# Order tables dealt anew and repeated waits left out in a fused attention and MLP block

### What is the reference?

```python
h = layernorm(x) * (1 + ca) + sa
q, k, v = split(layernorm_affine(h) @ wqkv_l, 3)
light = softmax(window(q) @ look_around(k).T * scale) @ look_around(v) @ wo_l
iq, ikv = top256(h @ rt_q), top256(h @ rt_kv)
hq, (hk, hv) = rms(h[iq]) @ wq_h, split(rms(h[ikv]) @ wkv_h, 2)
heavy = zeros.at[iq].set(softmax(hq @ hk.T * scale) @ hv @ wo_h)
x = x + ga * (light + heavy)
h = layernorm(x) * (1 + cb) + sb
y = square(relu(h @ W_fc.T)) @ W_proj.T
x = x + gb * (spike_count_of_5_steps(y) / 5)
```

### What was edited?

All three tables are dealt anew: most stages and units stay in their phase or move by one, and change places within it. In the last batch the second MLP product is given out in halves (`Y0`, `Y1`) where it was whole (`YA`). In the first and last batch, some phases now form the scores ahead of the product with the values; in the loop the same three phases as before do.

```diff
 PHASES = [
-    ["copy_out", "normalize", "copy_pT", "minimum", "gather", ("HT", 0), "exp0", ("K", 1), "exp1", ("HT", 1),
-     ("V", 3), "invert"],
-    ["copy_pT", "exp0", "normalize", "copy_out", "minimum", ("HO", 0), ("LO", 3), "stats1a", "invert",
-     ("HO", 1), "rstd1", "exp1", "stats1b"],
+    ["copy_out", "normalize", "minimum", "copy_pT", ("HT", 0), "exp0", ("K", 1), ("HT", 1), ("V", 3), "exp1",
+     "invert"],
+    ["copy_pT", "copy_out", ("LO", 3), "normalize", "minimum", "stats1a", ("HO", 0), ("HO", 1), "invert",
+     "exp0", "exp1", "gather", "stats1b"],
...
-    ["copy_out", "normalize", ("Y0", 6), ("Y1", 6), "minimum", "exp0", "exp1", "copy_pT", ("LO", 0),
-     ("NV", 2), ("NK", 0), "pick0", ("FD", 7), "invert"],
+    ["copy_out", "normalize", ("Y0", 6), ("FD", 7), ("Y1", 6), "minimum", "exp0", ("LO", 0), "copy_pT",
+     ("NV", 2), "invert", "exp1", ("NK", 0)],
...
 FIRST_PHASES = [
...
-    ["normalize", "copy_pT", "copy_out", "minimum", ("HV", 0), "exp0", ("HK", 1), "exp1", "spots1", "pick0",
-     "norm2", "invert"],
+    ["normalize", "copy_pT", "copy_out", "minimum", ("HV", 0), "norm_rows", "pick0", "exp0", "exp1", "spots1",
+     ("HK", 1), "invert", "norm2"],
...
 LAST_PHASES = [
...
-    ["normalize", "copy_pT", "copy_out", "minimum", ("FC", 2), "exp0", ("YA", 1), "exp1", ("FD", 2),
-     ("FC", 3), ("FD", 3), ("Q", 2), ("Q", 3), ("YA", 2), ("K", 3), "invert"],
+    ["copy_out", "copy_pT", "normalize", ("Y0", 1), ("Q", 2), ("FC", 2), "minimum", "exp0", ("Q", 3),
+     ("FC", 3), ("FD", 2), "exp1", ("Y1", 1), ("Y0", 2), ("K", 3), "invert"],
...
 SCORES_FIRST = {
     "loop": [5, 6, 8],
-    "first": [],
-    "last": [],
+    "first": [2, 3, 4, 5, 11],
+    "last": [2, 6, 7, 8, 10],
 }
```

A wait that an earlier wait of the same engine on the same semaphore already covers is no longer written. This is done at nearly every wait of TensorE, VectorE and ScalarE, and at a few of GpSimd's:

```diff
+        passed = {}
+        def fresh(eng, semaphore, count):
+            if count <= passed.get((id(eng), id(semaphore)), -1):
+                return False
+            passed[id(eng), id(semaphore)] = count
+            return True
...
-                eng.wait_ge(drained[bank], count)
+                if fresh(eng, drained[bank], count):
+                    eng.wait_ge(drained[bank], count)
```

```diff
-            def turn(n, slots):
-                pe.wait_ge(probs_ready, n + 1)
+            def turn(n, slots, copied_last):
+                if copied_last and n > 0:
+                    if fresh(pe, pT_copied, n):
+                        pe.wait_ge(pT_copied, n)
+                if fresh(pe, probs_ready, n + 1):
+                    pe.wait_ge(probs_ready, n + 1)
                 if n > 0:
-                    pe.wait_ge(pT_copied, n)
+                    if fresh(pe, pT_copied, n):
+                        pe.wait_ge(pT_copied, n)
...
             def attend(segment, b, n, slots, ps_out):
-                pe.wait_ge(pT_copied, n + 1)
+                if ps_out is ps_units:
+                    for bank in (last_bank[0], 1 - last_bank[0]):
+                        if fresh(pe, drained[bank], in_banks[bank]):
+                            pe.wait_ge(drained[bank], in_banks[bank])
+                    attended[0] = n + 1
+                if fresh(pe, pT_copied, n + 1):
+                    pe.wait_ge(pT_copied, n + 1)
                 if n > 0:
-                    pe.wait_ge(oT_copied, n)
-                if ps_out is ps_units:
-                    for bank in range(BANKS):
-                        pe.wait_ge(drained[bank], in_banks[bank])
-                    attended[0] = n + 1
+                    if fresh(pe, oT_copied, n):
+                        pe.wait_ge(oT_copied, n)
...
             def project(segment, b, i, half=None):
                 if half != 1:
-                    pe.wait_ge(hid_high, n + 1)
                     pe.wait_ge(*low_made_of(segment, b, i))
+                    if fresh(pe, hid_high, n + 1):
+                        pe.wait_ge(hid_high, n + 1)
```

More of the change, by code:

```diff
@@ new lines @@
+    ["minimum", "normalize", "copy_pT", "copy_out", ("WP", 2), "0compare1b", ("WF", 2), "invert", "rstd1",
+     "exp0", "exp1", ("K", 3), "0spots1"],
+    ["normalize", "copy_out", "center_b", "minimum", "copy_pT", ("WF", 1), "exp0", ("0IX", 1), "early1",
+     "exp1", ("Q", 3), "modulate", "stats2", ("WF", 3), ("HT", 0), "router0", ("HT", 1), "invert"],
+    ["copy_pT", "minimum", "copy_out", "exp0", "normalize", ("HQ", 0), "exp1", ("WP", 1), ("WP", 0),
+     "router1", "invert", ("WP", 3), ("SR", 0)],
@@ new lines @@
+    ["normalize", "minimum", "copy_pT", ("HK", 0), "copy_out", "compare0a", "compare0b", "exp0", "exp1",
+     "invert", ("HQ", 1), ("SR", 1)],
+    ["normalize", "spots0", "copy_out", "minimum", ("IX", 0), "exp0", "compare1a", "rstd2", "exp1", ("HV", 1),
+     "invert", "compare1b", "copy_pT"],
+    ["normalize", "copy_pT", "copy_out", "minimum", ("HV", 0), "norm_rows", "pick0", "exp0", "exp1", "spots1",
+     ("HK", 1), "invert", "norm2"],
+    ["copy_pT", "copy_out", "minimum", ("ZT", 0), ("ZT", 1), "normalize", ("LO", 0), ("LO", 1), "exp0",
+     ("NQ", 0), ("IX", 1), "invert", "exp1"],
@@ L138 @@
-    ["normalize", "copy_pT", "copy_out", "y11", "y12", "y13", "join", ("LX", 1), "y14", "add_half",
-     "stats_half", "y15"],
+    ["copy_out", "minimum", "copy_pT", ("HT", 0), "invert", "gather", "exp0", "exp1", ("K", 1), ("HT", 1),
+     "normalize", ("HQ", 0), ("V", 3)],
+    ["copy_out", "normalize", "minimum", ("HO", 0), "exp0", "invert", ("HO", 1), "exp1", "copy_pT"],
+    ["copy_out", ("LO", 3), "minimum", "invert", "normalize", ("HK", 0), "add", "exp0", "exp1", "copy_pT",
[17 rows of a table added]
+     "stats_half"],
@@ L549, in square_low @@
             if i == 1:
-                eng.wait_ge(hid_low, FT * (B - 1))
-            else:
-                eng.wait_ge(low, count - 1)
+                if fresh(eng, hid_low, FT * (B - 1)):
+                    eng.wait_ge(hid_low, FT * (B - 1))
+            else:
+                if fresh(eng, low, count - 1):
+                    eng.wait_ge(low, count - 1)
             if i >= FT + 2:
-                eng.wait_ge(last_low[i % 2], (i - FT) // 2)
+                if fresh(eng, last_low[i % 2], (i - FT) // 2):
+                    eng.wait_ge(last_low[i % 2], (i - FT) // 2)
             eng.tensor_tensor(square, hid_relu[:, i % 2, cols], hid_relu[:, i % 2, cols],
                               ALU.mult).then_inc(squared, 1)
-            eng.wait_ge(squared, count)
-            eng.wait_ge(hid_high, FT * (b - 1) + i + 1)
+            if fresh(eng, squared, count):
+                eng.wait_ge(squared, count)
+            if fresh(eng, hid_high, FT * (b - 1) + i + 1):
+                eng.wait_ge(hid_high, FT * (b - 1) + i + 1)
             if i < FT:
@@ L572, in final @@
             sp2 = spikes(n)[:, half, :].rearrange("p (t d) -> p t d", t=2)
-            eng.wait_ge(gate_b_loaded, 16 * n + 16)
-            eng.wait_ge(y_free, 2 * n + half + 3)
+            if fresh(eng, gate_b_loaded, 16 * n + 16):
+                eng.wait_ge(gate_b_loaded, 16 * n + 16)
+            if fresh(eng, y_free, 2 * n + half + 3):
+                eng.wait_ge(y_free, 2 * n + half + 3)
             eng.tensor_tensor(sp2, sp2, gate_b[:, :].unsqueeze(1).to_broadcast([P, 2, D]),
                               ALU.mult).then_inc(out_chain, 1)
-            eng.wait_ge(out_chain, 2 * n + half + 1)
+            if fresh(eng, out_chain, 2 * n + half + 1):
+                eng.wait_ge(out_chain, 2 * n + half + 1)
             eng.tensor_tensor(sp2, sp2, x2_rows(n)[:, 2 * half:2 * half + 2, :], ALU.add).then_inc(final_ready, 1)
@@ L929, in unit @@
                     if segment == "start":
-                        act.wait_ge(cols_loaded, 48)
-                    act.wait_ge(h1_ready, b + 2)
+                        if fresh(act, cols_loaded, 48):
+                            act.wait_ge(cols_loaded, 48)
+                    if fresh(act, h1_ready, b + 2):
+                        act.wait_ge(h1_ready, b + 2)
                     if segment == "loop":
-                        act.wait_ge(h2_low, 2 * b)
+                        if fresh(act, h2_low, 2 * b):
+                            act.wait_ge(h2_low, 2 * b)
                     act.activation(full[:, i, :], ps[:, :], ACT.Identity, bias=ln_cols[:, 1, i:i + 1],
@@ L939, in unit @@
                     n = b - 1
-                    act.wait_ge(xT_low, 2 * B if segment == "tail" else 2 * b + 2)
+                    if fresh(act, xT_low, 2 * B if segment == "tail" else 2 * b + 2):
+                        act.wait_ge(xT_low, 2 * B if segment == "tail" else 2 * b + 2)
                     if segment == "loop":
-                        act.wait_ge(h1_ready, b + 2)
+                        if fresh(act, h1_ready, b + 2):
+                            act.wait_ge(h1_ready, b + 2)
                     if segment == "tail":
-                        act.wait_ge(h2_low, 2 * b - 2)
+                        if fresh(act, h2_low, 2 * b - 2):
+                            act.wait_ge(h2_low, 2 * b - 2)
```

(197 more changed lines are left out.)

132 lines of the change are left out of this document (83 added, 49 removed), and 86 rows, old and new, of tables (FIRST_PHASES, LAST_PHASES, PHASES).

### What did one profiled run look like?

How to read it: one execution, slowest core, us unless ns; L and a number is a source line. 1 busy time by engine, 2 the same in 40 slices (tenths; PEclk the granted TensorE clock), 3 DMA queues, 4 the chain that set the end, 5 groups by cost and what they waited for, 6 DMA issues and landing times.

```text
span 884.5 us, 22588 instructions
## 1 busy us (share of the span) xinstructions
PE 778.7 (88%) x8722; PEld 631.2 (71%) x8722; DVE 585.4 (66%) x1692; ACT 602.6 (68%) x1656; POOL 214.8 (24%) x274
## 2 busy tenths in 40 slices
PE   5766798899989999899989998899989998798786
PEld 2545576688767877688767877688767877677676
DVE  5687844786667755886677755785677755532655
ACT  3465666788667876788667866788667866587433
POOL 3213030213412132213412132213312132100335
PEclk8968999999999999999999999999999999989989
DMA  8410110200131002200131002200121000200100
GB/s 319 147 37 20 61 52 5 91 2 25 38 96 50 25 20 73 90 3 25 36 97 49 26 24 68 91 1 29 34 97 49 25 26 31 90 2 1 46 22 24
DMA packets 32872, 45.26 MB, mean 51 GB/s; under 512 B 3336, under 2 KB 28176, under 8 KB 32544
## 3 DMA queue, kind: packets, MB, share of 16 engines
q1 hardware_dynamic: 29648, 37.53, 12.6%
q0 software_dynamic: 2304, 6.29, 2.3%
q10 hardware_dynamic: 816, 0.00, 0.0%
HBM read 32.52 MB, written 14.97 MB: 54 GB/s over the span
## 4 chain that ended last, share of the span: by engine, by line
PE 64%; DVE 9%; ACT 8%; issue 4%; DMA 2%; POOL 1%; DVEq 0%; ACTq 0%; POOLq 0%; SPq 0%
PE ps_units L1112 26%; PE ps_y L1253 10%; PE ps_units L1172 6%; PE ps_units L1360 4%; PE ps_units L1177 3%; PE ps_scores L1300 3%; PE ps_units L1343 3%; PE ps_turned L1316 3%; ACT probs L1012 2%; DVE late L1645 2%; ACT hT L964 1%; DMA routed_out<-late,picks 1%; DMA hn<-routed_out 1%; DVE loT L1645 1%; ACT probs L1024 1%
## 5 line engine op out<-in xcount | busy, mean ns | idle before, releaser
L1012 ACT ACTIVATE probs<-ps_scores,row_min 128x192 f32<-128x192 f32 (+2 forms) x384 | 159.9, 426 | 30.7 <-DVE row_min L1624 15.6
L1024 ACT ACTIVATE probs<-probs,row_inv 128x192 f32<-128x192 f32 (+2 forms) x384 | 146.0, 455 | 39.2 <-DVE row_inv L1633 39.2
L1112 PE MATMUL ps_units<-xT,wqkv 128*128 128x512 f32 x384 | 104.5, 411 | 9.0 <-DVE loT L1645 3.4
L1253 PE MATMUL ps_y<-wprojT,hid_parts 128*128 128x256 f32 x720 | 103.3, 288 | 0.9 <-POOL hid_parts L560 0.9
L1253 PEld LDWEIGHTS ps_y<-wprojT,hid_parts 128*128 128x128 f32 x720 | 92.7, 188 | 9.0 <-issue 5.5
L1112 PE MATMUL ps_units<-h_parts,wfcT 128*128 128x512 f32 x336 | 92.1, 409 | 6.6 <-ACT hid L979 2.1
L1112 PEld LDWEIGHTS ps_units<-xT,wqkv 128*128 128x128 f32 x384 | 71.0, 192 | 29.6 <-issue 7.6
L1035 ACT ACTIVATE probsT<-ps_turned 128x768 f32<-128x768 f32 x64 | 51.6, 806 | 52.9 <-PE ps_units L1349 35.1
L1012 ACT ACTIVATION_READ_ACCUMULATOR probs<-ps_scores,row_min 128x1 f32 x384 | 77.9, 203 | 0.0
L1112 PEld LDWEIGHTS ps_units<-h_parts,wfcT 128*128 128x128 f32 x336 | 59.7, 191 | 22.0 <-issue 8.8
L1316 PEld LDWEIGHTS ps_turned<-ident,probs 64*128 64x128 f32 x1280 | 48.2, 141 | 33.6 <-issue 24.8
(11 more groups left out here) (212 smaller groups left out, 1652.4 us busy)
## 6 DMA issues: line engine op xcount, KB each, us to landing
xa<-in_L_attn_x SPq DMA_DIRECT2D x8, 512.0 KB, 4.0
normed_rows<-hn SPq DMA_DIRECT2D x8, 512.0 KB, 3.0
lx<-in_L_attn_x SPq DMA_DIRECT2D x8, 512.0 KB, 3.9
hn<-routed_out SPq DMA_DIRECT2D x7, 512.0 KB, 4.0
routed_out<-zero_rows SPq DMA_DIRECT2D x14, 256.0 KB, 4.2
out_x<-hid SPq DMA_DIRECT2D x12, 256.0 KB, 2.2
gates_ab<-mod_rows SPq DMA_DIRECT2D x16, 128.0 KB, 3.9
full<-mod_rows SPq DMA_DIRECT2D x7, 256.0 KB, 4.2
```

Of the source, the lines that this page charges most:

```text
L1012: ins = act.activation(probs[:, n % 2, a, probs_columns(s, part)], ps_scores[:, part, a * SEL + lo:a * SEL + hi], ACT.Exp, bias=row_min[:, ...
L1024: ins = act.activation(rows, rows, ACT.Identity, scale=row_inv[:, n % 2, part, a:a + 1])
L1112: ins = pe.matmul(ps, w(wi, k, w_cols), a(ai, k, a_cols), start=(n == 0), stop=(n == 3 * KD - 1))
L1253: ins = pe.matmul(ps_y[t // 2][:, (t % 2) * D:(t % 2 + 1) * D], hid_parts[hi][:, i % 2, t * P:(t + 1) * P], wprojT[wi][:, f, :], start=(f ...
```

### What were the times without the change?

| what | value |
|---|---|
| median of 3 executions | 888.31 us |
| lowest of them | 885.09 us |
| the profiled execution | 886.48 us, its span 884.5 us |
| TensorE busy (matmul) | 778.7 us, 88% of the span |
| VectorE busy | 585.4 us, 66% |
| ScalarE busy | 602.6 us, 68% |
| GpSimd busy | 214.8 us, 24% |
| chain that ended last | TensorE 64%, VectorE 9%, ScalarE 8%, issue 4%, DMA 2%, GpSimd 1% |

### Did it help?

The kernel now needs 3.0% less time.

The changed kernel takes 861.45 us (median of 4 executions, 860.62 to 862.27), the kernel before 887.52 us on the same chip (median of 4). The ratio is 0.9704, with a 95% interval of 0.9685 to 0.9722: 3.0% faster, 26 us. One execution of the kernel before, at 4058.51 us, lies far outside all the others and is left out of the ratio; the median of the other three is 886.73 us.

The account below looks back on a forecast made before the run. The prediction took TensorE to bound the kernel where the change acts. It summed 6 us from the loop, 3 from the first batch and 1 from the last to 10 us, from 888.3 to about 878 us, range 861 to 895.

Parts of the forecast that it names:

- TensorE bounds the kernel, and the loop can win back at most 47 us: Loop: TensorE, busy 98.2 of 106 us, leaves at most about 7.8 us a batch, near 47 us over six batches.
- A reordering can shift holes but seldom removes them; 1 us for each of the loop's six batches: Loop: both banks still alternate between units and attention, so the gain was taken as 1 us a batch, 6 us in all.
- Idle time that nothing in the profile explains, 7.6 us ahead of the projections, is what waits left out can cut: Whole span, ahead of the projections: 7.6 us of unexplained TensorE idle time in 14 places, which leaving out waits can cut.
- Waits left out can cut nothing but those 7.6 us, and the sum of 10 us has no term for them: Whole span: waits left out can cut only the unexplained 7.6 us, not the copy waits of 5.6 and 4.9 us.
- The last batch gives 1 us of its 12.7: Last batch: with halves to fill gaps, perhaps 1 us of the 12.7 us TensorE idles in 74 us.
- The first batch gives 3 us: First batch: scores ahead of the values in five phases may close about half of holes of 4.0 and 3.0 us, 3 us.
- The other side: one link of the softmax chain behind late work, 3 us longer in a phase of each batch: Loop: one phase a batch waits 3 us longer, ending at 906 us; chance of slower by over 2% was 0.10.

### Why was the prediction too small?

The main cause of the 26 us is the new tables. Of how they work, this much is shown: copies that empty TensorE's result banks stand behind less late work in VectorE's and ScalarE's queues, and two such moves alone took 5.3 us off the loop. With the new tables and the old waits the kernel took 867.62 against 887.3 us, a ratio of 0.9748 where the whole change has 0.9704. With the new waits and the old tables it took 876.08 us, a ratio of 0.9869. The parts overlap: the waits are worth 11 us on the old tables and 4 to 6 us on the new ones (by the ratios 0.9748 and 0.9704, or by the medians 867.62 and 861.45 us), where the intervals of the two ratios overlap (0.9702 to 0.9795 and 0.9685 to 0.9722).

- *TensorE bounds the kernel, and the loop can win back at most 47 us.* The bound held. TensorE's work in the loop stayed at 558 us, and all that the loop gained, 14.9 us, was idle time of TensorE (39.0 to 23.8 us). The ceiling was nearer 39 us than 47, because a stretch of 106 us was counted as one batch, and a batch took 99.5 us.
- *A reordering can shift holes but seldom removes them; 1 us for each of the loop's six batches.* This is the term that failed most. The loop gained 14.9 us, 2.5 us a batch; the new tables alone took 9.0 us from it and the new waits alone 7.0. The reason given was that the two PSUM banks for TensorE's results still alternate between filler work and attention. That is true, but it decides only who takes the bank. When it comes free is decided by what stands ahead of the copy that empties it in VectorE's and ScalarE's queues. That was shown by two moves in the old table with nothing else changed, GpSimd's scatter behind an addition and ScalarE's first MLP copy between two exponentials: 880.66 against 886.5 us, and 5.3 us off the loop. How much of the first move is the earlier root of GpSimd, and how much VectorE's own work, which ran 0.79 us faster without the addition beside it, was not parted. What the other moves of the new table do was not tried one by one.
- The Trainium skill, on the page "TensorE: Matmul & The Clock Gate", section "Architectural detail: the array is 16× 32×32, not 1× 128×128", says that the queues of ScalarE and VectorE are strictly first in, first out. The trace of the kernel before agrees: VectorE waited 0.61 us for GpSimd's reciprocal root and then modulated rows with it (`h`) from 458.93 us on; the last exponential, which the reciprocal behind `h` needs, ended at 459.56 us, and the attention products that the copy behind it needs at 459.9 us, but reciprocal and copy started at 460.52 and 460.61 us, after all of `h`.
- *Idle time that nothing in the profile explains, 7.6 us ahead of the projections, is what waits left out can cut.* This reading failed. With the new waits on the old tables these holes stayed: they were listed as waits for VectorE's copy of the attention output, 12.6 us where the copy had 4.9 and the unexplained holes 7.6. The hole of 0.81 us in a loop batch that the profile calls "issue" fell to 0.19 us with all waits in place, when the two moves let that copy come earlier; the product starts 0.10 us after the copy's end in both traces.
- *Waits left out can cut nothing but those 7.6 us, and the sum of 10 us has no term for them.* Too small as well: the new waits (repeats left out, TensorE's order changed) gave 11.2 us on the old tables, the leaving out by itself 8.1. A wait that is an instruction of its own also delays the start of what follows it, at places that the prediction had booked to other engines. In one batch two such holes shrank by 0.05 to 0.06 us each, and 302 of these instructions went on TensorE; 69 went on the other engines, and what those gave was not measured apart.
- *The last batch gives 1 us of its 12.7.* The 12.7 us were the idle time of 74 us of that batch, and 9.0 are left there. From its start to the end of the kernel the last batch gave 8.5 us, the second large miss. The new tables alone gave 7.2, of which 7.0 lie ahead of its last turning, TensorE's transposition of the attention weights of the last pair (93.0 to 86.0 us). Part of that is only moved: one projection of values now stands ahead of the point from which the last batch is counted, and so in the loop, about 1.4 us by an estimate from six products at the 0.23 us that lie between their starts in the trace. Part is the clock: before, TensorE's granted clock was at half speed for 10.2 us after it had idled 2.73 of 5.10 us, and with 20 products that nothing reads put into the holes there the clock stayed at full speed; that stretch up to the last turning took 91.6 us, 1.5 less, and the whole last batch with the tail 138.9 instead of 141.6 us. The remainder of the 7.0 us, about 4, is put down to the order by what is left over; which of its moves bring it was not tried one by one.
- The Trainium skill, on the page "TensorE: Matmul & The Clock Gate", section "Terms", puts the cost of time at a lowered clock at about that time multiplied by the share of the clock that is missing, which gives an estimate of 10.2 × 0.5 = 5.1 us here. The measured 1.5 to 2.7 us differ and decide. TensorE was idle for 2.5 of these 10.2 us, 1.81 of them in one wait for VectorE, so VectorE and not TensorE's clock set a part of the stretch; that this is the whole difference is not shown.
- *The first batch gives 3 us.* It gave 2.2 us, but not as forecast: the hole of 4.0 us grew to 5.4 and one of 2.2 us opened, while that of 3.0 us shrank to 1.5. A kernel whose first batch was as before took 107.1 us there instead of 105.0, so 2 us are within what this stretch varies by.
- *The other side: one link of the softmax chain behind late work, 3 us longer in a phase of each batch.* This did not come: of the twelve intervals between turnings in a batch of the loop none became longer by more than 0.12 us in the changed kernel.

What stays open is the order of TensorE's waits. With the old order the changed kernel took 863.71 us instead of 861.45, and with the old tables 879.18 instead of 876.08 us, but the intervals overlap. In single traces the loop was 1.9 and 3.0 us longer with the old order, where the same loop in two kernels differed by 0.5 us; so the order probably gives 2 to 3 us.

### What carries over to other kernels?

When the busiest engine idles in many short holes behind a shared buffer, look up who frees the buffer and what stands ahead of that copy in its queue: work that waits for a third engine there holds up everything behind it, and moving it can be free. Idle time for which a profile names no cause can be a wait for another engine, so it is no proof that only instruction overhead is to be won. Price many holes by trying one or two moves, since a ceiling from busy time says nothing about how much of it a reordering reaches: here two moves gave 5.3 us of the loop, all of them with the waits 14.9, and the ceiling was 39.

### What was not expected of the hardware?

Repeated waits are not free: with 302 fewer of them on TensorE and 69 fewer on the other engines, on the same tables and in the same order, the kernel took 879.18 instead of 887.3 us. With 20 products that nothing reads in its holes, TensorE's clock stayed at full speed where it had been at half for 10.2 us, yet that saved only 1.5 us up to the last turning and 2.7 of the 141.6 us to the end. And two of VectorE's instructions took 0.78 and 0.95 us while GpSimd added rows, where the same instruction took 0.48 us in the kernel in which GpSimd did that earlier; that the addition is the cause is suggested by the two traces and was not tested by itself.
